# Expert tiles as straight-line code with a first layer in one fp32 product, and a reordered seam and routing step in a graph layer on one core

## What was changed

The expert steps are all written out, so that tile numbers are constants; TensorE and VectorE read each tile's expert number once, at the end of an earlier step. The first expert layer is one fp32 product of 128 columns for each of four chunks, from weights that are no longer split; VectorE's subtraction that made the low half of the input and one of its two additions go, and so does the splitting of that weight in the nodes stage. In mixing, two edge items are handled at steps 10, 14, 18, 22, 26 and 30. In routing, VectorE handles the group's first tile before the places. At the seam, the first groups' aggregates are loaded as soon as the edge sums are complete, ahead of the last mixing steps' stores.

```diff
-def tile_turns(eng, body, tail):
-    for k in range(16):
-        body(0, k)
-    with eng.Fori(1, XT // 16) as it:
-        for k in range(16):
-            body(it, k)
-    for k in range(XT % 16 + tail):
-        body(XT // 16 + k // 16, k % 16)
+def tile_steps(body, tail):
+    for s in range(XT + tail):
+        body(s)
...
-            now = 0 if t < 6 else 1 + (t in (12, 20, 28))
+            now = 0 if t < 6 else 1 + (t in (10, 14, 18, 22, 26, 30))
...
-        splits = [(w1rT, W1r, None), (w1lT, spare, w1l_d), (w2rT, spare, w2r_d), (f1, spare, f1_d),
+        splits = [(w1rT, W1r, None), (w1lT, spare, w1l_d), (w2rT, spare, w2r_d),
                   (f2, spare, f2_d), (w2lT, W2l, None)]
-        split_at = (0, 9, 15, 21, 27, 33)
+        split_at = (0, 9, 15, 21, 27)
...
             part_in(0, 0)
+            sp.wait_ge(e_mm, 2 * NT)
+            part_in(1, 1)
+            sp.wait_ge(e_sc, 16 * 2 * NT)
+            agg_in(0, 0)
             mix(PAIRS, 5)
+            sp.wait_ge(m_p, NT - TG)
+            agg_in(1, 1)
             mix(PAIRS + 1, 1)
             sp.wait_ge(m_p, NT)
+            agg_in(2, 2)
+            agg_in(3, 3)
             part_in(3, 3)
-            sp.wait_ge(e_gl, 2 * NT)
-            sp.wait_ge(m_st[0], 16 * PAIRS)
-            part_in(1, 1)
             sp.wait_ge(m_st[1], 16 * PAIRS)
             part_in(2, 2)
-            sp.wait_ge(e_sc, 16 * 2 * NT)
-            for k in range(4):
-                agg_in(k, k)
+            sp.wait_ge(m_st[0], 16 * PAIRS)
...
+                x2(0)
                 if active(g, 3, NG):
                     places()
-                x2(0)
                 x2(1)
                 x2(2)
...
                 if active(s, 4, XT):
-                    e = dve.value_load(tabE[0:1, bass.ds(16 * turn4 + k4, 1)], min_val=0, max_val=EXP - 1)
+                    e = expert_of[s - 4]
                     dve.wait_ge(x_h, s - 3)
-                    dve.tensor_tensor(xt1[:, b, :], bank[2 + b][:, EH:P],
-                                      b1s[:, bass.ds(e, 1), :].rearrange("p a h -> p (a h)"), ALU.add
-                                      ).then_inc(x_hs, 1)
                     need(dve, x_ht, s - 5)
-                    dve.wait_ge(x_hs, 2 * (s - 4) + 1)
                     dve.tensor_tensor(xhs[:, b, :].rearrange("p (a h) -> p a h", a=2),
                                       bank[2 + b][:, None, 0:EH].to_broadcast([P, 2, EH]),
-                                      xt1[:, b, None, :].to_broadcast([P, 2, EH]), ALU.add).then_inc(x_hs, 1)
-                if active(s, 2, XT):
-                    dve.wait_ge(x_ev, s - 1)
-                    low_half(dve, xT_[1][:, b, :, :], chunks(bank[b]), xT_[0][:, b, :, :]).then_inc(x_lo, 1)
+                                      b1s[:, bass.ds(e, 1), :].to_broadcast([P, 2, EH]), ALU.add).then_inc(x_hs, 1)
...
+            def next_expert(u):
+                if 0 <= u < XT:
+                    expert_of[u] = pe.value_load(tabE[0:1, u:u + 1], min_val=0, max_val=EXP - 1)
...
                 if active(s, 3, XT):
-                    e = pe.value_load(tabE[0:1, bass.ds(16 * turn3 + k3, 1)], min_val=0, max_val=EXP - 1)
-                    pe.wait_ge(x_lo, s - 2)
-                    need(pe, x_hs, 2 * (s - 4))
+                    e = expert_of[s - 3]
+                    pe.wait_ge(x_ev, s - 2)
+                    need(pe, x_hs, s - 4)
                     for c in range(KC):
-                        pe.matmul(bank[3 - b][:, :], xT_[0][:, 1 - b, c, :],
-                                  W1x[:, bass.ds(e * (KC * P) + c * P, D)], start=c == 0, stop=False)
-                    for c in range(KC):
-                        last = pe.matmul(bank[3 - b][:, 0:EH], xT_[1][:, 1 - b, c, :],
-                                         W1x[:, bass.ds(e * (KC * P) + c * P, EH)],
-                                         start=False, stop=c == KC - 1)
+                        last = pe.matmul(bank[3 - b][:, 0:P], xT_[:, 1 - b, c, :],
+                                         W1x[:, bass.ds(e * (KC * EH) + c * EH, P)], start=c == 0, stop=c == KC - 1)
                     last.then_inc(x_h, 1)
...
+                next_expert(s - 2)
+            tile_steps(expert, 8)
```

More of the change, by code:

```diff
@@ L111, in split_d @@
             return [nc.dram_tensor(f"{name}_{n}_d", shape, F32) for n in ("high", "low")]
-        w1l_d, w2r_d, f1_d, f2_d = (split_d(w, [P, KC * D]) for w in ("w1l", "w2r", "f1", "f2"))
+        w1l_d, w2r_d, f2_d = (split_d(w, [P, KC * D]) for w in ("w1l", "w2r", "f2"))
         hT_d = nc.dram_tensor("hT_d", [NG, P, KC * GROUP], F32)
@@ L182, in build @@
         phq = [at("phi_q0", 18), at("phi_q1", 4)]
-        w1s = at("W1_split", 19, dt=F32R, shape=[P, EXP, KC, 2, EH])
-        W1x = at("W1x", 0, dt=F32R, shape=[P, EXP * KC * P + 3 * P])
+        W1x = at("W1x", 0, shape=[P, EXP * KC * EH + EH])
         W2a, W2b = at("W2_twice", 16, dt=F32R, shape=[P, EXP, D]), at("W2_low_b2", 19, dt=F32R, shape=[P, EXP, D])
@@ L219, in build @@
         xn = at("x_xn", 2.25, shape=[P, 2, D])
-        xT_ = [at("x_xnT_high", 2.75, dt=F32R, shape=[P, 2, KC, P]), at("x_xnT_low", 3.25, dt=F32R, shape=[P, 2, KC, P])]
-        xt1, xhs = at("x_t1", 3.75, shape=[P, 2, EH]), at("x_h", 3.875, shape=[P, 2, P])
+        xT_, xhs = at("x_xnT", 2.75, shape=[P, 2, KC, P]), at("x_h", 3.875, shape=[P, 2, P])
         xid = at("x_id", 4, dt=I32, shape=[P, 4, 8])
@@ L312, in build @@
         x_sc = [sem(f"x_scattered{k}") for k in range(4)]
-        x_xn, x_tr, x_ev, x_lo = sem("x_xn"), sem("x_transposed"), sem("x_xnT_high"), sem("x_xnT_low")
+        x_xn, x_tr, x_ev = sem("x_xn"), sem("x_transposed"), sem("x_xnT")
         x_h, x_hs, x_ht = sem("x_hidden"), sem("x_hidden_bias_and_rows"), sem("x_hidden_turned")
@@ L477, in edge_low @@
                 low_half(pool, G_low[:, j, :], G[:, j, :], G_high[:, j % 2, :]).then_inc(e_gl, 1)
-        splits = [(w1rT, W1r, None), (w1lT, spare, w1l_d), (w2rT, spare, w2r_d), (f1, spare, f1_d),
+        splits = [(w1rT, W1r, None), (w1lT, spare, w1l_d), (w2rT, spare, w2r_d),
                   (f2, spare, f2_d), (w2lT, W2l, None)]
-        split_at = (0, 9, 15, 21, 27, 33)
+        split_at = (0, 9, 15, 21, 27)
         def split_parts(i, q):
-            if splits[i][2] is f1_d:
-                return w1s[:, :, q, 0, :], w1s[:, :, q, 1, :], raw[:, 0, q, :].rearrange("p (e h) -> p e h", e=EXP)
             return splits[i][1][0][:, 0, q, :], splits[i][1][1][:, 0, q, :], raw[:, 0, q, :]
@@ L548, in nodes @@
                         for n in range(2):
-                            made = (w1s[:, 4 * n:4 * n + 4].rearrange("p e c n h -> p (e c n h)").bitcast(F32)
-                                    if splits[i][2] is f1_d else flat(spare[n]))
-                            sp.dma_start(splits[i][2][n][:], made).then_inc(s_kept, 16)
+                            sp.dma_start(splits[i][2][n][:], flat(spare[n])).then_inc(s_kept, 16)
                     if i + 1 < len(splits):
@@ L563, in _ @@
             sp.wait_ge(a_rp, NT)
-            sp.wait_ge(s_kept, 32 * 4)
+            sp.wait_ge(s_kept, 32 * 3)
             for n in range(2):
@@ L699, in route @@
                     sp.dma_start(pad[:, :], pad_in).then_inc(r_pad, 16)
-                    for n in range(2):
-                        sp.dma_start(W1x[:, TG * D * n:TG * D * (n + 1)].bitcast(F32),
-                                     f1_d[n][:]).then_inc(s_f, 16)
+                    sp.dma_start(W1x[:, 0:EXP * KC * EH], f1).then_inc(s_f, 16)
                 if g == 16:
@@ L718, in _, with expert @@
             sp.wait_ge(r_tb, TB)
[L720 to L726, removed]
+            def expert(s):
+                need(sp, x_xn, s - 5)
+                row = sp.value_load(tabS[0:1, s:s + 1], min_val=0, max_val=EXP * REG - P)
+                sp.dma_start(xs[:, s % 16, :], xs_d[bass.ds(row, P), :]).then_inc(x_in[s % 8], 16)
+            tile_steps(expert, 0)
             for k in range(4):
@@ L809, in _, with expert @@
             group_steps(route, 3)
-            def expert(turn, k):
-                s = 16 * turn + k
+            def expert(s):
                 if active(s, 9, XT):
-                    i4 = (k - 9) % 4
-                    need_apart(pool, x_o, s - 8)
+                    i4 = (s - 9) % 4
+                    pool.wait_ge(x_o, s - 8)
                     pool.indirect_dma_start(out, bass.IndirectOffsetOnAxis(ap=xid[:, i4, 0:1], axis=0),
                                             xo[:, i4, :], None).then_inc(x_sc[i4], 16)
-            tile_turns(pool, expert, 9)
+            tile_steps(expert, 9)
         @block.scalar
@@ L1001, in _, with expert @@
             group_steps(route, 2)
-            def expert(turn, k):
-                s, b = 16 * turn + k, k % 2
+            def expert(s):
+                k, b = s % 16, s % 2
                 if active(s, 2, XT):
@@ L1007, in expert @@
                     need(act, x_h, s - 3)
```

(74 more changed lines are left out.)

## What the kernel has to compute

```python
def reference(x, src, dst, ...):                      # x [10000, 512] fp32, 10000 edges
    xn = _layernorm(x)
    # graph part: twice  segment_sum(h[src], dst) / max(deg, 1) @ W_l.T + h @ W_r.T + b, a tanh between
    # attention part: q, k, v = split(xn @ w_qkv); phi = elu(. @ proj) + 1 per head (8 heads of 64);
    #                 out = phi(q) @ (phi(k).T @ v) / (phi(q) . sum(phi(k))), then @ w_proj + b_proj
    x = x + gnn(xn, ...) + mix(xn, ...)
    # experts, top 1 of 8, hidden size 64
    xf = _layernorm(x)
    idx = argmax(xf @ Wr + br)                        # gate of a softmax over one logit
    for e in range(8):
        h = relu(xf @ W1[e] + b1[e])                  # [., 512] x [512, 64]
        oe = h @ W2[e] + b2[e]                        # [., 64] x [64, 512]
        out = out + where(idx == e, gate * oe, 0)
    return x + out
```

## The kernel as it stood

| stretch of the span, us | what runs | TensorE busy | VectorE | ScalarE | granted clock | DMA share, GB/s |
|---|---|---|---|---|---|---|
| 0 to 2612.5 | all | 2423.5 (93%) | 1769.3 | 1115.4 | 0.976 | 196 |
| 1600 to 1700 | mixing, early | 90.65 | 74.76 | 29.70 | 0.93 | 0.79, 216 |
| 1783 to 2050 | mixing, steady | 265.79 | 227.03 | 88.21 | 1.00 | 0.82, 229 |
| 2050 to 2130 | end of mixing, seam | 53.68 | 36.16 | 11.79 | 0.87 | 0.72, 217 |
| 2130 to 2330 | routing | 156.73 | 154.30 | 116.63 | 0.98 | 0.77, 290 |
| 2350 to 2612.5 | experts | 230.43 | 207.71 | 139.09 | 0.97 | 0.55, 172 |

### Its profile

One profiled execution on the slowest core, in us unless ns is written; L12 is line 12 of the kernel. 1 busy time (PEld: TensorE's weight loads), 2 busy tenths in 40 slices (PEclk: granted clock), 3 DMA queues, 4 the chain that ended last, 5 costly groups with the idle time before them and its releaser, 6 DMA issues.

```text
span 2612.5 us, 38702 instructions
## 1 busy us (share of the span) xinstructions
PE 2423.5 (93%) x11497; PEld 1916.2 (73%) x11498; DVE 1769.3 (68%) x3696; ACT 1115.4 (43%) x2051; POOL 1177.8 (45%) x1091
## 2 busy tenths in 40 slices
PE   5999999999999998999999989899999957759997
PEld 4788888888888886888888656677777745547675
DVE  5577777767777763434344368788888748857887
ACT  3445455444444443434444333232333325545554
POOL 5676767666666661000000035555555526542333
PEclk8999999999999999999999989999999979989999
DMA  9866656455555545545444457787888778946554
GB/s 374 258 179 189 191 164 187 121 150 140 130 140 142 128 122 177 211 182 193 177 167 172 169 189 219 216 237 212 237 230 231 201 258 326 348 178 188 181 181 136
DMA packets 160226, 511.42 MB, mean 196 GB/s; under 512 B 30338, under 2 KB 30850, under 8 KB 127602
## 3 DMA queue, kind: packets, MB, share of 16 engines
q1 hardware_dynamic: 110916, 381.71, 41.4%
q0 software_dynamic: 49200, 128.35, 21.8%
HBM read 265.93 MB, written 244.06 MB: 195 GB/s over the span
## 4 chain that ended last, share of the span: by engine, by line
PE 75%; DMA 11%; DVE 7%; issue 3%; ACT 2%; SPq 1%; POOL 1%; DVEq 0%; POOLq 0%; ACTq 0%
PE bank L1363 50%; DMA agg_d<-O,eidx 8%; PE bank L1414 8%; PE bank L1370 5%; PE bank L1614 4%; PE bank L1478 2%; DVE st L1226 1%; DVE r_rows L1223 1%; PE bank L1617 1%; PE bank L447 1%; PE bank L1547 1%; PE bank L448 1%; ACT r_xn L974 1%; DMA a_x<-in_x 1%; DVE pd L1188 1%
## 5 line engine op out<-in xcount | busy, mean ns | idle before, releaser
L408 POOL DMA_INDIRECT agg_d<-O,eidx x160 | 272.2, 1701 | 237.0 <-DMA agg_d<-O,eidx 172.8
L344 POOL TENSOR_TENSOR G_low<-G,G_high 128x512 fp32r<-128x512 f32 x160 | 241.3, 1508 | 210.4 <-ACT G_high L469 210.3
L391 POOL DMA_INDIRECT G<-y_d,esrc x80 | 86.3, 1079 | 527.2 <-DMA y_d<-b_y 514.2
L427 DVE SCALAR_TENSOR_TENSOR Sj<-erow,dstf,tri 128x128 f32<-128x128 int32 x160 | 195.4, 1221 | 38.8 <-DMA agg_d<-O,eidx 38.5
L469 ACT CAST G_high<-G 128x512 fp32r<-128x512 f32 x160 | 99.3, 620 | 174.3 <-DVE G L1073 166.4
L816 POOL DMA_INDIRECT out<-x_out,x_id x87 | 83.4, 959 | 184.1 <-DVE x_out L1318 179.9
L944 ACT CAST qz_high<-low 128x512 fp32r<-128x512 f32 x80 | 49.6, 621 | 238.6 <-PE bank L1363 138.8
L436 DVE SCALAR_TENSOR_TENSOR eidx<-cnt,todump,dstf 128x1 int32<-128x1 f32 x160 | 143.8, 898 | 7.6
L771 POOL TENSOR_TENSOR pd<-pd,low 128x512 f32<-128x512 f32 (+1 forms) x80 | 142.0, 1775 | 0.0
L344 POOL TENSOR_TENSOR a_xn_rows_low<-a_x,a_xn_rows_high 128x512 fp32r<-128x512 f32 x80 | 141.6, 1770 | 0.2 <-ACT a_xn_rows_high L842 0.2
L344 DVE TENSOR_TENSOR a_phi_low<-low,a_phi_high 128x512 fp32r<-128x512 f32 x80 | 60.0, 751 | 111.5 <-ACT a_phi_high L837 111.5
(11 more groups left out here) (229 smaller groups left out, 7459.6 us busy)
## 6 DMA issues: line engine op xcount, KB each, us to landing
x_rows<-xs_d SPq DMA_DIRECT2D x87, 260.0 KB, 2.7
agg_d<-zero SPq DMA_DIRECT2D x20, 1040.0 KB, 20.3
b_agg<-agg_d SPq DMA_DIRECT2D x20, 1040.0 KB, 8.8
a_x<-in_x SPq DMA_DIRECT2D x20, 1024.0 KB, 6.9
agg_d<-z_halves SPq DMA_DIRECT2D x20, 1024.0 KB, 5.8
q_d<-q_rows SPq DMA_DIRECT2D x80, 256.0 KB, 2.4
r_d<-r_rows SPq DMA_DIRECT2D x80, 256.0 KB, 3.8
r_in<-r_d SPq DMA_DIRECT2D x20, 1024.0 KB, 6.8
```

The lines of the kernel that those rows point to most:

```text
L344: return eng.tensor_tensor(out_, full, high.bitcast(F32), ALU.subtract)
L391: pool.indirect_dma_start(G[:, j, :], None, table, bass.IndirectOffsetOnAxis(ap=esrc[:, b, j:j + 1], axis=0)).then_inc(e_g[j], 16)
L408: pool.indirect_dma_start(agg, bass.IndirectOffsetOnAxis(ap=eidx[:, j, 0:1], axis=0), O[:, j, 0:width], None, compute_op=ALU.add).then_inc ...
L427: dve.scalar_tensor_tensor(Sj[:, :], row, dstf[:, b, j:j + 1], tri[:, :], ALU.is_equal, ALU.mult, accum_out=cnt[:, j:j + 1]).then_inc(e_cn ...
```

## Forecast, written ahead of the run

TensorE was taken to set the expert stage's pace, and a VectorE, ScalarE and TensorE loop routing's. Savings of 52, 23, 13 and 4 us sum to 92 us, giving 2524 us, between 2500 and 2556.

## Timing with the edit

The kernel now needs 3.3% less time.

The kernel takes 2527.07 us (median of 4 runs, 2522.62 to 2530.6), against 2614.33 us for the kernel before beside it. The ratio is 0.9666, with a 95% interval of 0.9647 to 0.9684: 87 us less. The profiled execution took 2525.53 us, with a span of 2523.7 us.

A forecast was written before the change was run, and what follows sets the result against it.

The forecast's parts named there:

- the expert stage: Expert steps: TensorE sets the pace, falling from 2.87 to about 2.2 us a tile; 52 us saved.
- the edge steps and the seam: Mixing and its handover to routing: 4 us net from doubled edge steps, 13 us from aggregates loaded ahead.
- The term for its products: Expert first layer on TensorE: split products hold it about 1.4 us a tile; an fp32 twin in routing takes 0.97.
- one gap of up to 0.3 us: Expert step on TensorE: issue gap before the split first layer, behind the register load.
- Routing: Routing's 9.88 us group loop: one tile's sums fill VectorE's idle time before the places; 1.3 us over 18 steps, 23 us.
- suspected to keep a part of it: Routing: DMA at 0.77 busy rises to about 0.9 and may keep some of the gain.
- The seam: Mixing to routing: a 5.4 us store and 9.6 us aggregate load lie in series; loading ahead gives 13 us.
- The doubled edge steps: Mixing: three more cost up to 20 us early and give up to 25 at its end; 4 us net gain.

## Afterwards

### Why the prediction hit the time, and where its terms did not hold

The forecast was 2524 us, between 2500 and 2556; the kernel took 2527.07 us, from 2614.33. The main cause of the outcome is the expert stage, which went from 267.3 to 198.6 us in the two traces, 68.7 of the 88.8 us between their spans (87 us between the medians). Reordering routing gave the other 20. That the total fits so closely is luck: the expert stage gave 16.7 us more than the forecast had for it, and the edge steps and the seam, put at 17 us together, gave nothing.

- **The expert stage was put at 52 us and gave 68.7.** The mechanism held: TensorE set the pace before and after. The term for its products was right: four wide and four narrow products, 1.30 us a tile from the first one's start to the next operation's where the expert numbers were loaded ahead, became 0.89 us in fp32, and what is left to this part of the stage's change is 36.8 us. An fp32 product of 128 columns took 0.22 us (0.89 us for four), about as much as a 512-column product of the split kind in mixing, 0.23 us (5.48 us for 24), both at a clock of 1.00. By the Trainium skill, "FP8 and Floating Point Precision", section "TensorE Precision Notes", true FP32 takes four passes through the array; the trace agrees. What was mis-sized is all that isn't a product. It had been read as one gap of up to 0.3 us that would partly stay, giving 2.2 us a step. That gap is the one ahead of the products. Ahead of their weight loads the kernel before shows four times as much "issue", 37.6 us in the 56 steps from 2400 to 2560 us, 0.67 us a step:

```profile
L1614 PEld LDWEIGHTS bank<-W1x,x_xnT_high 128*128 128x128 f32 x223 | 38.4, 187 | 41.6 <-issue 37.6
```

  With the steps written out alone, the kernel before took 2603.05 us instead of 2613.81 and its expert stage fell by 13.5 us; with the expert numbers loaded ahead as well it took 2588.02 us and the stage fell by 18.3 more. The step went from 2.87 to 2.67, 2.46 and, with the fp32 layer, 2.06 us. So loop and register loads together were worth 31.8 us by the stage (25.8 by the medians), nearly as much as the arithmetic. The forecast's own sum slipped as well: from 2.87 to 2.2 us is 0.67 us a step and not the 0.62 that it used, which would have made 56 us.

- **Routing was put at 23 us and gave 20.** With the places put back ahead of the first tile's sums, the changed kernel took 2547.08 us, 20.0 us more, and its step went from 8.74 to 9.88 us. The saving of a step is 1.14 us and not the 1.3 that was taken, of a tile's 1.65 us of sums. VectorE's idle time had room for no more than 1.2 us of them, as its wait ahead of the places in the kernel before shows (160 us, 16 steps):

```profile
DVE r_place L1248 <- PE bank L1573: 19.4, 16, 1.2
```

  And TensorE and ScalarE form a loop of 8.74 us that now ends last. The DMA engines, which had been suspected to keep a part of it, were busy for 0.90 of the time, and the chain of waits names none of their transfers in the steady steps.

- **The seam was put at 13 us, and gave that only beside the new edge steps.** With only the old order of loads back, the changed kernel took 2541.7 us, 14.6 us more: a store of 4.88 us and a load of 9.58 us stood on the path again. But with the edge steps of the kernel before, the new order took 2524.42 us and the old one 2522.67, which can't be told apart (ratios 0.9662, 0.9635 to 0.9689, and 0.9648, 0.9624 to 0.9671). The store and the load in series were read rightly. What the forecast missed is that the new order puts the last two stores behind the wait for the last edge addition. With the old edge steps that addition ended at 2106.41 us, after the last product, and the last store then took 12.34 us among the loads.

- **The doubled edge steps were put at 4 us of gain and gave none.** In the old order of the loads they cost 19.0 us (2541.7 against 2522.67 us), in the new one 2.7 (2527.07 against 2524.42), within the intervals. This is the step of the reasoning that failed. It had said that TensorE waited at mixing's end for the last edge additions, so that finishing them earlier would give back up to 25 us. It hardly waited: from 2050 to 2090 us of the kernel before it was busy for 37.66 of 40 us, with products that the chain of waits did not name because it followed the additions there, and then without a gap until its last product ended at 2106.0. The chain's length in DMA additions was taken for idle TensorE time. What the new steps did was only the bad half, early. From 1520 to 1725 us TensorE was busy for 178.40 us, against 193.71 before, and in mixing its waits for the edge items' low halves on GpSimd rose from 8.2 to 21.1 us.

  The busy time from 1520 to 1725 us in the kernel before:

```profile
1520.00:1725.00 205.00, 193.71 (x743) 137.95 (x743) 156.80 (x288) 63.36 (x115) 110.43 (x82) 0.96 0.74 205
```

  And in the kernel after:

```profile
1520.00:1725.00 205.00, 178.40 (x684) 128.65 (x685) 159.48 (x296) 61.93 (x112) 112.90 (x84) 0.94 0.74 201
```

  The last product then ended at 2120.8 us instead of 2106.0, and routing began where it had begun before: the new order at the seam hid the delay. With edge steps and seam both as they were, the otherwise changed kernel took 2522.67 us.

- **What stays open.** With the old edge steps mixing ends 15 us earlier, and neither order of the loads turned that into time. Whether one between the two could, with the stores ahead of the wait for the edge sums, wasn't tried. Nor was the fp32 product run with VectorE's old work kept. With the split layer and loads ahead VectorE was busy for 148.13 of 160 us, 2.28 us a step, more than the 2.06 us that the step takes now. This suggests that the removed subtraction mattered too, but it is argued and not shown. Nor do the runs part the loop from its computed addresses, or one register load fewer on TensorE from the other's earlier place.

### What to carry to other kernels

Where a short step (here under 3 us) reads an index into a register, try to make that load an earlier step's work: ask the trace for the "issue" time ahead of the first instruction that uses the register, and look at weight loads too, as they showed 37.6 us of it here where the products showed 9.1. Before finishing a serial chain earlier, check that the busy engine is idle while the chain runs; the chain of waits names one path, and the busy time of the same stretch tells whether the other engine had work. When one part starts its successor earlier, price what all transfers of the seam ask of the DMA engines in that short stretch, and which stores stand in a queue behind a load that waits for something else.

### What the runs showed of the hardware that was not expected

A step in the hardware loop of 16 steps cost about 0.2 us more than the same step written out (2.87 against 2.67 us, computed addresses included). Most of that is in every step and not at the loop's edges: within one turn, 14 steps from 2435.54 to 2475.28 us took 2.84 us each. Two register loads on TensorE and one on VectorE in the step that uses them cost 0.2 us a step more than one on each, placed at the end of an earlier step (2.67 against 2.46 us). With loads and stores crowded into one seam, a store that takes about 5 us alone (4.88 and 5.43 us) took 12.34 us while the core moved 407 GB/s.
